# A batch-bound matmul of TensorE and the scale made from it, both moved within the step of a fused mixing and low-rank kernel

### What does this kernel compute?

```python
# x (128, 32, 512), itok (128,) in 0..15, cond_weights (16, 32, 32)
h = einsum('bct,bcd->bdt', x, cond_weights[itok])        # each batch mixes its 32 channels
z = einsum('bsd,od->bso', h, W) + b                      # W 512 x 512
u = einsum('bsd,edr->ebsr', h, A)                        # 8 experts of rank 16: 128 columns
m = einsum('ebsr,ero,e->bso', u, B, p_scores)
gamma = minimum(0.5 * norm(z) / (norm(m) + 1e-6), 1.0)   # norms over the last axis
return x + z + gamma * m
```

### What was edited?

From step 1 on, the matmul of the bounds runs behind the first of the four chunks of z of tile 1, where it stood ahead of the product u (in step 1: ahead of z of tile 1). VectorE makes the scale behind the bias of z of tile 0 and ahead of the low part of u, where it stood ahead of that bias (in step 1 it stood there already). No instruction is added or left out.

```diff
@@ VectorE, step @@
-                if has_next and later(s):
-                    next_scales(s, par)
                 add_bias(0)
                 if isinstance(s, int) and s == 0:
                     sum_a()
                     scale_b()
-                if isinstance(s, int) and s == 1:
+                if has_next and in_half(s + 1):
                     next_scales(s, par)
                 dve.wait_ge(ut_hi_done, s + 1)
@@ TensorE, step @@
                 else:
                     product_z(0)
-                if has_next and later(s):
-                    bound_next(s)
                 product_u()
                 if has_next:
-                    if isinstance(s, int) and s == 1:
-                        pe.wait_ge(r_base_done, 1)
+                    product_z(1, range(1))
+                    if in_half(s + 1):
+                        if isinstance(s, int) and s == 1:
+                            pe.wait_ge(r_base_done, 1)
                         bound_next(s)
-                    product_z(1)
+                    product_z(1, range(1, K))
                     mix_channels(0, s + 1, pair + par, 1 - par)
```

### What did one profiled run look like?

The page is one execution under the profiler, slowest core; times in us unless marked ns, Lnnn a source line. Parts: engine busy times, 40 slices in busy tenths (PEclk is TensorE's granted clock), DMA queues, the critical chain, the costliest instruction groups (busy, mean ns, idle before and its releaser), DMA issues.

```text
span 186.4 us, 3705 instructions
## 1 busy us (share of the span) xinstructions
PE 167.0 (90%) x971; PEld 105.4 (57%) x971; DVE 124.3 (67%) x291; ACT 104.5 (56%) x321; POOL 100.4 (54%) x175
## 2 busy tenths in 40 slices
PE   7999999599898989989898989989898998989960
PEld 2588786356464646556464636546463655646520
DVE  4566879955758676675768567575867667575834
ACT  5846959328364472927545482846546292754361
POOL 4722639356564646666473756656464666645022
PEclk9999999979999999999999999999999999999996
DMA  5591231323334141433323231432423233330113
GB/s 208 194 240 62 63 118 58 120 77 100 116 67 154 67 120 60 116 113 104 128 56 120 100 126 62 116 116 65 147 77 120 60 116 113 91 141 0 64 52 114
DMA packets 12449, 19.29 MB, mean 104 GB/s; under 512 B 2329, under 2 KB 3610, under 8 KB 12442
## 3 DMA queue, kind: packets, MB, share of 16 engines
q1 hardware_dynamic: 10698, 17.50, 29.7%
q10 hardware_dynamic: 720, 1.18, 1.8%
q0 software_dynamic: 1024, 0.53, 1.2%
HBM read 10.81 MB, written 8.39 MB: 103 GB/s over the span
## 4 chain that ended last, share of the span: by engine, by line
PE 39%; issue 20%; POOL 15%; ACT 10%; DVE 7%; DMA 5%; POOLq 2%; ACTq 0%; DVEq 0%; SPq 0%
PE z_ps L859 7%; PE z_ps L861 7%; PE z_ps L863 7%; POOL mix_row L327 6%; POOL resid L371 6%; PE h_ps L776 4%; PE u_ps L873 4%; PE u_ps L875 3%; PE u_ps L874 3%; ACT m_squares L469 3%; DMA x_sb<-in_x 3%; DVE z_sb L675 3%; ACT z_squares L464 2%; DMA mix_row<-in_cond_w,mix_index 2%; ACT ht_hi L409 2%
## 5 line engine op out<-in xcount | busy, mean ns | idle before, releaser
L371 POOL TENSOR_TENSOR resid<-z_sb,x_sb 128x512 f32<-128x512 f32 x32 | 41.1, 1285 | 30.6 <-DVE z_sb L675 26.9
L859 PE MATMUL z_ps<-w_hi,ht_hi 128*128 128x512 f16 (+1 forms) x124 | 47.8, 385 | 0.0
L861 PE MATMUL z_ps<-w_lo,ht_hi 128*128 128x512 f16 (+1 forms) x124 | 47.7, 385 | 0.0
L863 PE MATMUL z_ps<-w_hi,ht_lo 128*128 128x512 f16 (+1 forms) x124 | 47.5, 383 | 0.0
L464 ACT ACTIVATE z_squares<-z_sb 128x512 f32<-128x512 f32 x32 | 20.2, 632 | 33.3 <-DVE z_sb L675 31.3
L409 ACT CAST ht_hi<-h_ps 128x512 f16<-128x512 f32 (+1 forms) x32 | 18.5, 577 | 33.1 <-PE h_ps L776 33.0
L776 PEld LDWEIGHTS h_ps<-mix,x_sb 128*128 128x128 f32 x256 | 33.4, 191 | 4.8 <-issue 0.7
L776 PE MATMUL h_ps<-mix,x_sb 128*128 128x128 f32 x256 | 33.6, 275 | 0.4 <-DVE mix L559 0.4
L327 POOL DMA_INDIRECT mix_row<-in_cond_w,index_now x28 | 27.9, 995 | 6.4 <-issue 4.9
L529 DVE TENSOR_TENSOR ht_lo<-h_ps,ht_hi 128x512 f16<-128x512 f32 x28 | 19.2, 685 | 9.8 <-ACT ht_hi L409 9.8
L708 DVE SCALAR_TENSOR_TENSOR out_sb<-m_ps,gam,resid 128x512 f32<-128x512 f32 x31 | 23.3, 751 | 2.3
(11 more groups left out here) (108 smaller groups left out, 227.5 us busy)
## 6 DMA issues: line engine op xcount, KB each, us to landing
x_sb<-in_x SPq DMA_DIRECT2D x32, 256.0 KB, 2.7
out<-out_sb SPq DMA_DIRECT2D x31, 256.0 KB, 2.0
w_raw<-in_w_t ACTq DMA_DIRECT2D x4, 256.0 KB, 4.2
mix_row<-in_cond_w,index_now POOLq DMA_INDIRECT x28, 2.6
a_raw<-in_a_t SPq DMA_DIRECT2D x1, 256.0 KB, 3.0
bias_all<-in_bias SPq DMA_DIRECT2D x1, 256.0 KB, 5.0
b_raw<-in_b_lora SPq DMA_DIRECT2D x1, 256.0 KB, 5.7
out<-out_sb SPq DMA_DIRECT2D x1, 128.0 KB, 1.7
```

Of the source, the lines that this page charges most:

```text
L371: nc.gpsimd.tensor_tensor(resid[j][:, :], z_sb[j][:, :], x_sb[par][j][:, :], ALU.add)\
L859: nc.tensor.matmul(z_ps[j][:, :], h_hi[:, k, rows_j], wt_hi[:, k, :], start=(k == 0), stop=False)
L861: nc.tensor.matmul(z_ps[j][:, :], h_hi[:, k, rows_j], wt_lo[:, k, :], start=False, stop=False)
L863: last = nc.tensor.matmul(z_ps[j][:, :], h_lo[:, k, rows_j], wt_hi[:, k, :], start=False, stop=(k == K - 1))
```

### How fast was the old version?

| What | Value |
|---|---|
| median of 3 runs | 186.45 us (186.16 to 186.45) |
| profiled execution, its own time | 188.21 us |
| its span in the trace | 186.4 us, mean granted clock 0.982 |
| busy PE (TensorE matmul) | 167.0 us, 90% |
| busy DVE (VectorE) | 124.3 us, 67% |
| busy ACT (ScalarE) | 104.5 us, 56% |
| busy POOL (GpSimd) | 100.4 us, 54% |
| chain that ended last | PE 39%, issue 20%, POOL 15%, ACT 10%, DVE 7%, DMA 5% |
| load of x, issue to landing | 2.7 us in the median |

### Faster or slower?

New time over old: 0.9363, so faster.

The changed kernel takes 174.95 us (median of 4 runs, 173.99 to 175.33) against 186.45 us; the ratio is 0.9363, with a 95% interval of 0.9303 to 0.9422. The profiled execution of the changed kernel took 174.72 us, with a span of 172.9 us.

What follows compares the result with a forecast made beforehand. TensorE was taken to set the pace, idling ahead of the bound's matmul. Savings of 8.4 us over 12 steps plus 2.2 us around step 2, less 0.5 us, made 10.1 us: 176.3 us, between 173.8 and 179.8 us.

Steps and rivals of the forecast that it cites:

- The main cause: TensorE, pacing each step, idles ahead of the bound's matmul until GpSimd's cast: 11.5 us over 13 steps, nearly all removable.
- The stall: TensorE's idle time ahead of the bound, 0.68 to 0.85 us in the usual step; 0.7 us saved in each of 12 steps.
- The floor: Low part of h ahead of u on TensorE: only 0.17 us to spare, so no step much below 9.9 us.
- The 2.2 us around step 2: Saving at TensorE's longest wait, 1.9 us, in step 2, including up to 1.3 us from a higher granted clock afterwards.
- the 0.5 us for the late scale: Loss subtracted from the saving because the scale comes later in step 1.
- a late scale: Path from bound to end of first `mix`, 1.90 us, just fits behind the first chunk, where z lasts 1.94 us.
- The strongest case against: Scale queues on VectorE behind z of tile 1; mixing, residuals, loads wait over 0.9 us longer each step; about 188 us; slower 0.04.

### Why was the prediction right, and which of its terms were off?

**The main cause.** The prediction said that TensorE sets the pace, that it stands still ahead of the bound's matmul until GpSimd has cast the sums of x squared, and that the change fills this time with u and a chunk of z. That is what happened. A loop set the step before: behind z of tile 1 TensorE mixes the channels of the next step, behind the mixing ScalarE works its queue off up to the squares of x, the squares end in the cast, the cast in the bound, and the bound stood ahead of u and of the z that starts the next round. Rows of before, from the first mixed tile to the bound, and one of its waits:

```profile
95.52 0.58 ACT L409 CAST ht_hi<-h_ps 128x512 f16<-128x512 f32 x1 [2.32 <-PE h_ps L776]
...
99.90 0.61 ACT L456 ACTIVATE x_squares<-x_sb 128x512 f32<-128x512 f32 x1
...
100.77 0.19 POOL L354 TENSOR_TENSOR x_sum_bf<-x_sum 128x2 bf16<-128x2 f32 x1 [1.35 <-ACT x_squares L456]
```

```profile
ACT x_squares L456 <- DMA x_sb<-in_x: 1.0, 4, 0.5
```

The load of the next x, which follows the residual of tile 1, is a second way round, but ScalarE waited for one only 4 times, 1.0 us in all. The change takes u and a chunk, about 1.95 us of TensorE's work, out from behind the bound. With the wait alone taken away and the order kept (the bound computed from a constant tile), the kernel took 175.9 us, against 186.45 us before and 174.95 us with the change. The profile after shows what sets the step now: TensorE's own work and about 0.1 us of waiting for the low part of h, 9.68 us a step, with the cast ready 0.52 us before it is needed.

**The stall was mis-sized.** The prediction took the idle time that the profile gives ahead of the bound, 0.7 to 0.9 us, for all there was, and a step of 10.0 us: 0.7 us in each of 12 steps, 8.4 us. Measured: eleven steps, from the bound of step 3 to that of step 14, took 117.26 us before (47.80 to 165.06) and 106.50 us after (47.28 to 153.78), 10.66 and 9.68 us a step, 10.8 us in all. The mis-sized term is the idle time, which for these eleven steps adds up to 8.9 us: it counts from the modelled end of the last z matmul's record, 0.38 us after its start, while matmuls of z follow each other after 0.21 us, so 0.17 us of each stall hid under that record. The bound itself cost TensorE another 0.1 us ahead of u, 0.13 us where it costs 0.03 inside z; about as much is lost again by the wait for the low part of h. The Trainium skill, Perfetto Trace Analysis, Identifying the Most-Contended Engine, says that TensorE's matmul busy share is no good measure of how close a kernel is to its peak, because pipelined matmuls look smaller in the trace. The trace agrees that the share misleads, but here they look larger, with records of 0.38 us that start 0.21 us apart: in the step from 90.40 to 101.10 us TensorE counted as busy for 9.85 of 10.70 us, and not 0.85 but 1.02 us came off.

**The floor was right in kind and 0.2 us too high.** The prediction said that the low part of h has only 0.17 us to spare, so that the step cannot get much below 9.9 us. In both kernels it ends 2.58 us after z of tile 0 begins (97.50 to 100.08 before, 91.04 to 93.62 after). Counted from start to start it had nothing to spare: the matmul behind z could have begun at 99.88 + 0.21 = 100.09 us. After the change u starts 0.31 us behind z's last matmul instead of 0.21, and 0.11 us behind the end of the low part of h; with TensorE's half of the change alone, where u plainly waited for it, the second distance was 0.10 us (87.54 to 87.64). So the low part of h still holds TensorE up for about 0.1 us a step, at 9.68 us.

**The 2.2 us around step 2 less the 0.5 us for the late scale came out in size, in part by luck.** The forecast counted on the granted clock there, 0.88 behind the longest wait, and on a loss in step 1. The change moves the bound within its step, so these steps are counted from the start of u to the start of the next u. Rows of before, then of after:

```profile
35.69 0.27 PE L873 MATMUL u_ps<-ht_hi,a_hi 128*128 128x256 f16 x1
...
37.57 0.63 PE L859 MATMUL z_ps<-w_hi,ht_hi 128*128 128x512 f16 x1
38.00 0.63 PE L861 MATMUL z_ps<-w_lo,ht_hi 128*128 128x512 f16 x1
```

```profile
34.76 0.27 PE L871 MATMUL u_ps<-ht_hi,a_hi 128*128 128x256 f16 x1 [0.41 <-issue]
...
39.43 1.16 PE L774 MATMUL h_ps<-mix,x_sb 128*128 128x128 f32 x8 [0.58 <-POOL mix L346]
```

From step 1 to step 2 it took 12.43 us before (23.26 to 35.69) and 10.81 us after (23.95 to 34.76): of the longest wait 1.6 us went, and the rest stayed, since u then waits for the low part of h, which ends at 34.66 us. From step 2 to step 3 it took 12.23 us before (35.69 to 47.92) and 10.56 us after (34.76 to 45.32), but that difference is the clock's. Behind the 1.9 us of idle time and 0.9 us of work the granted clock of before fell: from 36.60 to 39.60 us it was 0.50, the lower level of 1.2 GHz, and the matmuls of z start 0.43 us apart. In two kernels with the same longest wait of 1.9 us and a clock of 1.00 (only `back` made early; only VectorE's order changed) these 12.23 us were 10.58 and 10.68. So without the fall step 2 gains nothing, because the loss for the late scale came there and not in step 1: TensorE waits 0.58 us for the first `mix`, and the step takes 0.9 us more than the usual 9.68. Without the clock the two terms thus gave 1.6 to 1.7 us, where the forecast had 1.7. With the 10.8 us that makes some 12.4 us; the profiled execution after the change came to u of step 1 0.7 us later than the one before, ahead of everything that the change moves.

The fall comes in some executions only: of 32 later ones of the kernel before 7 had a mean granted clock of 0.981 to 0.985, like the profiled one, and took 187.9 to 188.9 us; the others had 0.990 or more and took 186.3 to 188.4 us. The profiled one took 188.21 us, 1.76 us more than the median, so the spans differ by 13.5 us and the medians by 11.5 us, and the fall's 1.6 us are in the first alone. Whether the change rids the kernel of the fall for good is not shown: its four executions had 0.990 or more.

**What the prediction did not see: VectorE's half is needed.** It feared a late scale, and counted the scale's path alone. With only the bound moved on TensorE, the kernel took 186.15 us: the stall moved from the bound to u. VectorE then waits for the late bound ahead of the bias of tile 0, which by itself costs nothing. But `back`, a small product of 128x4 elements, is issued while GpSimd adds a residual and lasts until that ends, 1.04 us instead of 0.15; it holds the bias of tile 1, and behind it the square of z, the norm and output of tile 0 and the low part of h, which u needs. With the bound moved and `back` put next to the scale the kernel took 174.79 us, although VectorE waited for the bound as long. With the whole change `back` comes before the residual, and takes 0.15 us. In the kernel before, the long `back` cost nothing: making it short there left 186.39 us, since the wait ahead of the bound ended last.

**The strongest case against**, a scale that queues on VectorE until mixing, residuals and loads are late, was not far off: in the usual step the first `mix` is ready 0.43 us before TensorE wants it, and in step 2 TensorE waited 0.58 us for it.

### What carries over to other kernels?

A wait of an in-order engine for a small side result costs what stands behind it, so put independent work of the same engine between, at least as long as the wait, and count the wait from matmul start to matmul start rather than from the idle time. Look at the other end too: where the small result is consumed, the consumer's queue must not hold something that the moved engine needs next, or the stall only moves. A group whose busy time falls by as much as the kernel gains is not yet the cause; making that group short alone showed that it gained nothing.

### What did the runs show of the hardware that was not expected?

A VectorE product of 128x4 elements with both inputs in SBUF takes 0.15 to 0.2 us when no residual runs, and 1.04 us when it is issued while GpSimd adds a residual. It ends with the residual; rows of before:

```profile
93.23 1.26 POOL L371 TENSOR_TENSOR resid<-z_sb,x_sb 128x512 f32<-128x512 f32 x1
...
93.47 1.04 DVE L662 TENSOR_TENSOR back<-k_now,out_base 128x4 f32<-128x4 f32 x1
```

The residual ends at 94.49 us, `back` at 94.51. After the change it is issued ahead of the residuals, as a `mix` ends:

```profile
87.09 0.45 POOL L346 TENSOR_TENSOR mix<-own_block,scaled_row 128x128 f32<-128x128 f32 x1
...
87.49 0.15 DVE L662 TENSOR_TENSOR back<-k_now,out_base 128x4 f32<-128x4 f32 x1
...
88.51 2.50 POOL L371 TENSOR_TENSOR resid<-z_sb,x_sb 128x512 f32<-128x512 f32 x2
```

The Trainium skill, SBUF — State Buffer, Who interferes with whom, states that a VectorE instruction with two SBUF inputs contends with a GpSimd instruction that reads SBUF, and that issue order decides who blocks. The trace agrees: issued 0.24 us behind the residual, `back` took 1.04 us, up to the residual's end; issued ahead of the residuals, it took 0.15.
